# Perceiver layer in float32: the block-diagonal probabilities of self attention spread by two engines instead of one

## The edit

In `diagonal` Pool copies bands 0 and 1 instead of all four. A new `half_diagonal` on ACT copies bands 2 and 3 and counts them on a new semaphore `half_ready`. It stands in ACT's order behind the query copies of groups 1 and 2 of an attention (for groups 0 and 1), and at two places of the drain (for groups 2 and 3). TensorE's `attend_of` waits for both semaphores, as does DVE's transpose before it overwrites a `pr_t`. No arithmetic changes.

```diff
--- before.py
+++ after.py
@@ -299,6 +299,7 @@
         s_free, o_free, diag_zero, diag_ready = sem("s_free"), sem("o_free"), sem("diag_zero"), sem("diag_ready")
         shifted, exp_ready, pt_ready = sem("shifted"), sem("exp_ready"), sem("pt_ready")
         bo_added, z_ready = sem("bo_added"), sem("z_ready")
+        half_ready = sem("half_ready")
         top_ready, top_exp, weight_ready = sem("top_ready"), sem("top_exp"), sem("weight_ready")
         tanh_ready, silu_ready, h_hi, h_lo = sem("tanh_ready"), sem("silu_ready"), sem("h_hi"), sem("h_lo")
         down_half, down_full, down_read = sem("down_half"), sem("down_full"), sem("down_read")
@@ -528,11 +529,11 @@
                 pool.wait_ge(pt_ready, n + 1)
                 wait(pool, at_full, n - 1)
                 pool.drain()
-                for b in range(4):
+                for b in range(2):
                     rows = slice(32 * b, 32 * b + 32)
                     last = pool.tensor_copy(pt_diag[n % 2][rows, :, rows],
                                             pr_t[n % 2][rows].rearrange("p (n i) -> p n i", i=SEQ))
-                    if b < 3:
+                    if b < 1:
                         chain_d.step(last)
                         chain_d.wait()
                 last.then_inc(diag_ready, 1)
@@ -763,6 +764,18 @@
                     act.wait_ge(shifted, n - 8 + 1)
                 act.activation(pr[:], pr[:], ACT.Exp, scale=SCALE).then_inc(exp_ready, 1)
 
+            def half_diagonal(n):
+
+                act.wait_ge(pt_ready, n + 1)
+                wait(act, at_full, n - 1)
+                if n < 2:
+                    act.wait_ge(diag_zero, 4)
+                for b in range(2, 4):
+                    rows = slice(32 * b, 32 * b + 32)
+                    last = act.activation(pt_diag[n % 2][rows, :, rows],
+                                          pr_t[n % 2][rows].rearrange("p (n i) -> p n i", i=SEQ), ACT.Copy)
+                last.then_inc(half_ready, 1)
+
             def high_attend(layer, s, m):
                 n = 4 * ATTENTIONS.index((layer, s)) + m
                 act.wait_ge(at_full, n + 1)
@@ -780,6 +793,8 @@
                     if m >= 3:
                         high_attend(layer, s, m - 3)
                     copy_queries(layer, s, m)
+                    if 1 <= m <= 2:
+                        half_diagonal(first_n + m - 1)
                     if m < 2 and units_here is not None:
                         high_unit(units_here, (m,))
 
@@ -899,11 +914,13 @@
                 n = 4 * ATTENTIONS.index((layer, s)) + 3
                 high_tile(nxt_stage, nxt_s, 0)
                 high_tile(nxt_stage, nxt_s, 1)
+                half_diagonal(n - 1)
                 high_attend(layer, s, 1)
                 exp(n)
                 copy_tokens(nxt_stage, nxt_s, 0)
                 high_attend(layer, s, 2)
                 high_tile(nxt_stage, nxt_s, 2)
+                half_diagonal(n)
                 if ahead is not None:
                     high_unit(ahead, (0,))
                 copy_tokens(nxt_stage, nxt_s, 1)
@@ -926,11 +943,13 @@
             high_tile(2, 0, 0)
             high_tile(2, 0, 1)
             high_attend(1, 1, 1)
+            half_diagonal(14)
             high_unit(10, (1,))
             exp(15)
             high_attend(1, 1, 2)
             high_tile(2, 0, 2)
             high_tile(2, 0, 3)
+            half_diagonal(15)
             high_unit(11, (0,))
             high_attend(1, 1, 3)
             copy_logits(0)
@@ -1144,6 +1163,7 @@
                 chain_r.step(dve.tensor_tensor(flat, flat, r_den[:].unsqueeze(2).to_broadcast([P, 16, SEQ]), ALU.mult))
                 chain_r.wait()
                 wait(dve, diag_ready, n - 1)
+                wait(dve, half_ready, n - 1)
                 dve.transpose(pr_t[n % 2][:], pr[:]).then_inc(pt_ready, 1)
 
             def low_attend(layer, s, m):
@@ -1570,6 +1590,7 @@
             def attend_of(layer, s, m):
                 n = 4 * ATTENTIONS.index((layer, s)) + m
                 pe.wait_ge(diag_ready, n + 1)
+                pe.wait_ge(half_ready, n + 1)
                 wait(pe, o_free, n - 1)
                 for t in range(HT):
                     for a in range(4):
```

## What the kernel has to compute

```
def layernorm(x): return (x - mean(x)) / sqrt(var(x) + 1e-5)      # rows of 512

x = x + xattn(layernorm(x), ctx_768, mask, Wq, Wk, Wv, Wo)        # 257 keys of 384 for each sequence
x = x + attn(layernorm(x), Wq, Wk, Wv, Wo, bo)                    # self attention, 32 tokens a sequence
x = x + ffn_block(x)                                              # causal self attention and a 512-2048-512 MLP

def attn(x, Wq, Wk, Wv, Wo, bo):                                  # 16 heads of 32
    q, k, v = heads(x @ Wq.T), heads(x @ Wk.T), heads(x @ Wv.T)
    s = einsum('bhtd,bhsd->bhts', q, k) / sqrt(32)
    e = exp(s - max(s)); a = e / (sum(e) + 1e-8)
    return merge(einsum('bhts,bhsd->bhtd', a, v)) @ Wo.T + bo

def ffn_block(x):
    x = x + causal_attn(rmsnorm(x, n1_w), qkv_w) @ o_w.T
    h = rmsnorm(x, n2_w)
    w = sum(top2(softmax(h @ gate_w.T))); w = w / (w + 1e-9)
    return x + (silu(h @ up_w.T) @ down_w.T) * w
```

## Where the time went without the edit

| what | us or share |
|---|---|
| median of 3 runs (lowest, highest) | 832.85 (832.59, 833.15) |
| the profiled execution: its time, its span | 834.04, 832.2 |
| TensorE matmul busy | 806.0 (97%) |
| TensorE weight load busy | 640.1 (77%) |
| DVE busy | 421.0 (51%) |
| Pool busy | 363.1 (44%) |
| ACT busy | 319.3 (38%) |
| share of the chain that ended last: TensorE, DVE, DMA | 88%, 5%, 2% |
| granted TensorE clock, mean | 0.998 |
| the copies `pt_diag<-pr_t` on Pool, 64 | 40.0, 0.625 each |

### Profiler output for the unedited kernel

One profiled execution on the slowest core, in us unless ns is written; L12 is line 12 of the kernel. 1 busy time (PEld: TensorE's weight loads), 2 busy tenths in 40 slices (PEclk: granted clock), 3 DMA queues, 4 the chain that ended last, 5 costly groups with the idle time before them and its releaser, 6 DMA issues.

```text
span 832.2 us, 18450 instructions
## 1 busy us (share of the span) xinstructions
PE 806.0 (97%) x7414; PEld 640.1 (77%) x7414; DVE 421.0 (51%) x920; ACT 319.3 (38%) x676; POOL 363.1 (44%) x268
## 2 busy tenths in 40 slices
PE   5979899999999999999999999999998999999998
PEld 4867677777777777777787787877876778888886
DVE  5633444444444444443855587477767763545151
ACT  3223333333333333333436425354263343525140
POOL 2330734443434343446645363634355584335420
PEclk9999999999999999999999999999999999999999
DMA  7203111111111111113220010201102122243301
GB/s 266 97 4 93 50 48 47 47 47 47 47 47 47 47 47 47 47 58 103 76 78 26 27 51 2 77 26 52 51 2 77 62 95 74 99 152 102 102 1 50
DMA packets 21917, 52.42 MB, mean 63 GB/s; under 512 B 3056, under 2 KB 9328, under 8 KB 21744
## 3 DMA queue, kind: packets, MB, share of 16 engines
q1 hardware_dynamic: 21872, 51.79, 19.0%
HBM read 49.61 MB, written 2.16 MB: 62 GB/s over the span
## 4 chain that ended last, share of the span: by engine, by line
PE 88%; DVE 5%; DMA 2%; ACT 1%; issue 1%; POOL 1%; SPq 1%; POOLq 0%; ACTq 0%; DVEq 0%
PE proj L133 22%; PE proj L135 20%; PE proj L134 20%; PE quad L133 4%; PE quad L135 4%; PE quad L134 4%; PE quad L1502 2%; PE quad L1453 2%; PE tr L1485 2%; PE quad L1485 2%; PE quad L1566 1%; PE quad L1576 1%; DMA mask_raw<-in_mask 1%; DMA res<-in_ctx_main 1%; PE tr L1530 1%
## 5 line engine op out<-in xcount | busy, mean ns | idle before, releaser
L503 POOL TENSOR_TENSOR unit_lo<-raw,unit_hi 128x1024 fp32r<-128x1024 f32 x50 | 124.1, 2492 | 111.7 <-ACT unit_hi L728 111.0
L133 PE MATMUL proj<-unit_hi 128*128 128x512 f32 x384 | 158.2, 412 | 5.4 <-DVE unit_lo L1261 3.1
L135 PE MATMUL proj<-unit_hi,unit_lo 128*128 128x512 f32 x384 | 151.5, 394 | 0.0
L134 PE MATMUL proj<-unit_lo,unit_hi 128*128 128x512 f32 x384 | 151.1, 393 | 0.0
L133 PE MATMUL proj<-xt_s_hi,unit_hi 128*128 128x512 f32 x256 | 101.5, 396 | 1.1 <-DVE pr_t L1229 1.1
L134 PE MATMUL proj<-xt_s_lo,unit_hi 128*128 128x512 f32 x256 | 99.8, 390 | 0.0
L135 PE MATMUL proj<-xt_s_hi,unit_lo 128*128 128x512 f32 x256 | 99.7, 389 | 0.0
L133 PEld LDWEIGHTS proj<-unit_hi 128*128 128x128 f32 x384 | 73.0, 190 | 32.6 <-issue 14.8
L135 PEld LDWEIGHTS proj<-unit_hi,unit_lo 128*128 128x128 f32 x384 | 72.8, 190 | 16.2
L134 PEld LDWEIGHTS proj<-unit_lo,unit_hi 128*128 128x128 f32 x384 | 73.2, 191 | 13.4
L690 ACT ACTIVATE probs<-probs,exp_bias 128x257 f32<-128x257 f32 x128 | 63.5, 500 | 30.8 <-DVE exp_bias L997 30.8
(11 more groups left out here) (193 smaller groups left out, 1508.9 us busy)
## 6 DMA issues: line engine op xcount, KB each, us to landing
raw<-in_units SPq DMA_DIRECT2D x50, 512.0 KB, 3.7
res<-in_ctx_main SPq DMA_DIRECT2D x16, 768.0 KB, 4.4
x_raw<-in_x SPq DMA_DIRECT2D x8, 256.0 KB, 5.3
v_last_now<-vlast_scratch SPq DMA_DIRECT2D x64, 32.0 KB, 1.8
res<-in_x SPq DMA_DIRECT2D x2, 1024.0 KB, 6.1
out<-res SPq DMA_DIRECT2D x8, 256.0 KB, 3.3
mask_raw<-in_mask SPq DMA_DIRECT2D x16, 64.2 KB, 4.0
raw<-in_wq SPq DMA_DIRECT2D x1, 1024.0 KB, 10.9
```

The source lines that it names most:

```text
L133: pe.matmul(out, left[0], right[0], start=first, stop=False)
L134: pe.matmul(out, left[0], right[1], start=False, stop=False)
L135: return pe.matmul(out, left[1], right[0], start=False, stop=last)
L503: pool.tensor_tensor(lo[:, at, :], unit_raw[v], hi[:, at, :].bitcast(F32), ALU.subtract).then_inc(unit_ready, 1)
```

## Forecast, written ahead of the run

TensorE was taken to bound the kernel where the change acts. Losses of 1.1, 0.3, 1.5 and 1.3 us sum to 4.2, less about 0.2 for Pool's wait: 4.0 us more, 836.8 us, range 833.2 to 839.2.

## On the chip

New time over old: 1.0065, so slower.

The changed kernel took 838.52 us (median of 4 runs, 836.34 to 839.33) against 832.98 us (832.59 to 833.15) for the kernel before: ratio 1.0065, interval 1.0051 to 1.0079. It is slower by about 5.5 us, 0.65%. The profiled execution took 839.33 us, its span is 837.5 us at a granted clock of 0.998, the same clock as before.

The account below looks back on a forecast made before the run.

Parts of the forecast that it names:

- Nothing to win at the wait for Pool: Self attention stretch, 434 to 660 us: TensorE's only wait for the block-diagonal probabilities is 0.2 us, so fewer Pool copies return almost nothing.
- A half was put at 1.2 us, behind the wait for the transpose: On ACT, in order: two 32x512 copies of about 0.59 us each, 1.2 us together, standing behind the wait for DVE's transpose.
- The third attention: Last query copy ends at about 569.8 instead of 568.27 us, TensorE's last scores wait for it: about 1.5 us lost.
- The walk: Third attention, copy by copy: transpose to 564.4, half to 565.6, last key copy to 568.0, last query copy to 569.8 us.
- The second attention: Loss of 0.3 us by the same walk, as it has no unit copy and a shorter softmax.
- The drains: Stretches behind the attentions: no loss was forecast for them; the walk had TensorE wait at its last scores.
- The first and the fourth: First and fourth attention: losses of 1.1 and 1.3 us, estimated by the same walk as in the third.
- The sum: All four attentions: 4.2 us lost, less about 0.2 us of the wait for Pool, so 4.0 us more.
- The way to the other side: ACT's idle time and the drains' other waits swallow nearly all delays: 833.0 us, not slower; chance of the same 0.22.

## Review

### Why the prediction was right in its direction and short in its size

The prediction gave 836.8 us, with a range of 833.2 to 839.2; the kernel took 838.52 us, 5.5 us more than before, where 4.0 us more was forecast.

**The main cause.** ACT takes its instructions in order. Inside each attention the change puts two halves on it (a half is the two bands of one group that ACT now copies, 1.26 us). A half can't start before DVE has transposed the probabilities, and that is just when ACT is due to copy the next keys. Key copy, exponential and query copy slip, and with the exponential all that DVE does behind it. TensorE, 97% busy and almost without slack, then waits at three places: for a projection bank that the key copy frees (1.6 us in all), for the last query copy (1.9 us), and in the drains behind the attentions for DVE's low part of the next tokens (1.1 us). With the two halves inside the attentions given back to Pool, and the halves in the drains left on ACT, the kernel took 832.41 us, ratio 0.9999 (0.9987 to 1.0012) to the kernel before. The wait at these places without the copies took 833.61 us, and extra copies of the same length without the wait 832.67 us, both not to be told from the kernel before: on ACT it takes both together.

**What stays open.** In these three kernels Pool also had its four bands back for the groups inside the attentions. No kernel was run in which ACT's halves stand inside the attentions and Pool still does its old work, so Pool's part is read from traces alone. In the changed kernel Pool comes sooner to its other operations, and one of them stretches a DVE subtraction in the third attention, by which ACT idles 0.77 us. In the fourth attention ACT doesn't wait for such an instruction ahead of the last scores, and TensorE still loses 0.8 us at the last scores.

**Nothing to win at the wait for Pool: right.** The step was that TensorE waited 0.2 us in all for these probabilities. The wait went to zero. With half of the bands on ACT in the drains alone, where they do no harm, the trace shows TensorE 0.24 us earlier at the product that had waited and 0.4 us earlier at the end of that drain; the times show no gain (ratio 0.9999).

**A half was put at 1.2 us, behind the wait for the transpose: right.** It measured 1.26 us, as two copies of 0.626 us. By the Trainium skill, PSUM — Partial Sum Buffer, section "Engine vs sequencer instructions", the queues of ScalarE, VectorE and GpSimdE are strict FIFO, first in, first out. The trace agrees: in all eight places the key copy started without a gap behind the half or the unit copy, and nowhere waited for TensorE's result.

**The third attention: 1.5 us forecast, 1.4 measured, in part by luck.** The prediction walked through ACT's copies one by one, put the last query copy 1.5 us later, and had TensorE's last scores wait for it. Without the 3.26 us that had piled up ahead of this attention, the copy ended 1.6 us later. But two misses cancelled on the way. The walk had the transpose end at 564.4 us and the last key copy at 568.0; less the 3.26 us they ended at 563.6 and 567.3. It had set the transpose of the group before at about 556.2 us, where the trace of the kernel before has 555.8, and it left DVE's scaling of the probabilities as it was, which took 0.69 us instead of 1.10. Then ACT idled 0.77 us for a DVE subtraction that Pool's unit operation (it makes the low part of a weight unit) held up, and the walk had no term for that. The changed kernel:

```profile
568.39 2.40 POOL L504 TENSOR_TENSOR unit_lo<-raw,unit_hi 128x1024 fp32r<-128x1024 f32 x1
568.63 0.69 DVE L1148 TENSOR_REDUCE r_row_max<-pr 128x16 f32<-128x512 f32 x1
569.35 1.99 DVE L1150 TENSOR_TENSOR pr<-pr,r_row_max 128x512 f32<-128x512 f32 x1
571.37 0.63 ACT L765 ACTIVATE pr<-pr 128x512 f32<-128x512 f32 x1 [0.77 <-DVE pr L1150]
...
573.21 1.03 PE L1586 MATMUL quad<-k_diag,q_rt 128*32 128x128 f32 x29 [0.69 <-issue]
```

The same subtraction and the same Pool operation in the kernel before:

```profile
565.33 0.88 DVE L1131 TENSOR_TENSOR pr<-pr,r_row_max 128x512 f32<-128x512 f32 x1
565.75 2.71 POOL L503 TENSOR_TENSOR unit_lo<-raw,unit_hi 128x1024 fp32r<-128x1024 f32 x1
```

The subtraction takes 1.99 us instead of 0.88 (0.69 where Pool does nothing beside it), and ends 0.55 us after Pool's unit operation. With two bands fewer Pool comes to that operation sooner, ahead of the subtraction and not behind it. The reduction with one input, under the same Pool operation, keeps its 0.69 us. With a subtraction of 0.88 us ACT would not have idled, and the query copy would have been some 0.8 us late instead of 1.6, by an estimate from these rows.

**The second attention: the step that failed.** It was sized at 0.3 us, because it has no unit copy and a shorter softmax, and it lost 1.6 us: 0.8 us up to the last scores, and 0.8 us more in the drain, where TensorE waited for DVE's low part of the next tokens. The timeline of the kernel before, then of the changed kernel:

```profile
501.61 2.40 ACT L750 ACTIVATE k_diag<-proj 32x512 f32<-32x512 f32 x4 [1.62 <-PE proj L135]
```

```profile
503.75 1.26 ACT L775 ACTIVATE pt_diag<-pr_t 32x512 f32<-32x512 f32 x2 [2.10 <-DVE pr_t L1167]
505.04 2.39 ACT L751 ACTIVATE k_diag<-proj 32x512 f32<-32x512 f32 x4
507.45 0.63 ACT L765 ACTIVATE pr<-pr 128x512 f32<-128x512 f32 x1
...
507.48 0.50 PE L133 MATMUL proj<-xt_s_hi,unit_hi 128*128 128x512 f32 x1 [0.29 <-ACT k_diag L751]
```

The stage was 1.66 us late, so the key copy would have started at 503.27 us. The half starts only at 503.75, since in this attention DVE still has the rows of the next layer norm ahead of its first softmax and the transpose comes late. The key copy slips by 1.77 us, more than the 1.43 us that half and unit copy together cost in the first attention. What keeps DVE, in the kernel before:

```profile
495.07 1.77 DVE L1098 SCALAR_TENSOR_TENSOR v_tok<-res,r_mean_var,n_all 128x512 f32<-128x512 f32 x1
496.88 0.49 DVE L1101 TENSOR_SCALAR v_tok<-v_tok,r_root 128x512 f32<-128x512 f32 x1
497.28 0.68 DVE L1120 TENSOR_REDUCE r_row_max<-quad 128x16 f32<-128x512 f32 x1
```

The softmax (L1120) begins when those rows are done, 2.5 us after its scores started at 494.8 us; in the first attention it was 1.1 us. What decides is not how long the softmax takes but how close its end comes to the next key copy, and that was not looked up in this attention's own rows.

**The drains: a second step that failed.** The walk let TensorE lose time only ahead of its last scores. It had no term for what DVE, made late by the exponential, does to TensorE behind them. In the first drain TensorE lost 0.5 us there and in the second 0.8 us; over all four drains it was 1.1 us net.

**The first and the fourth: 1.1 us forecast, 1.0 measured; 1.3 forecast, 0.6 measured.** The first came out near by luck: at the last scores, where the walk had the loss, it was 0.5 us, and the other 0.5 us came in the drain. In the fourth the last scores are 0.8 us later, and a little is won back at a later wait. (ACT has a unit copy there too, between the last key copy and the exponential.) One reason for the smaller loss can be read from the transpose ahead of the second half: it came 0.37 us earlier in its stage, as DVE's scaling of the probabilities ahead of it took 0.69 us instead of 1.24 us. The forecast took DVE's times over unchanged.

**The sum.** By attention it forecast 1.1, 0.3, 1.5 and 1.3 us, together 4.2, and the trace shows 1.0, 1.6, 1.4 and 0.6, together 4.6 us. At the last scores alone it was 0.5, 0.8, 1.5 and 0.8 us, together 3.6: the total came as near as it did because the drains, which had no term, added 1.1 us. The rest up to the 5.5 us of the medians lies within what the stage before 434 us varies from run to run.

**The way to the other side** was that idle time of ACT swallows the delays (833.0 us). It does so for the wait alone and for the copies alone, but not for copies that hang on the wait.

### What to carry to other kernels

Moving work to an engine with 60% idle time says nothing on its cost: ask for the earliest start of the work (what it waits for) and the latest end that its place in the order allows, and compare the two with the idle gap there, stage by stage. An instruction that waits for a late result belongs behind the work of the same engine whose input is ready before it: with ACT copying its bands for 12 of 16 groups, none of them right ahead of the next key copy inside an attention, the kernel took 833.96 us (ratio 1.0007, interval 0.9995 to 1.0018), and the two halves ahead of the key copies made it 838.52 us. Follow a delay past the next wait, too: here 1.1 of 4.6 us came in through DVE, behind the products that wait for ACT. Where the consumer waited 0.2 us in all for the product, the faster producer gave back some 0.4 us in a trace and nothing that the times show.

### What the runs showed of the hardware

SBUF is the on-chip memory that the engines share. Pool's unit operation (two inputs, 2.40 us) stretched a DVE subtraction of two SBUF inputs, begun 0.96 us after it, to 1.99 us, where it takes 0.69 us alone, and left a reduction of one input at 0.69 us. By the Trainium skill, SBUF — State Buffer, section "Who interferes with whom", a DVE instruction with two SBUF inputs contends with a GpSimd instruction that reads SBUF, and the one that was issued first blocks the other. The trace agrees with both: the subtraction ended 0.55 us after Pool's operation. Where the subtraction had begun 0.42 us ahead of Pool, it took only 0.88 us, and Pool's operation 2.71 us instead of 2.40. A DVE instruction with a single small SBUF input, on 128x16 elements, was held up as well: 1.59 us instead of 0.17, to the end of Pool's operation. So the moment at which Pool is free isn't neutral for DVE even where nobody waits for Pool.

The profiles of the eight kernels, with the same instructions up to 434 us, reached that point with up to 2.3 us between them, at granted clocks of 0.994 to 0.998. A difference of 1 us in one profile is no finding in this kernel unless it arises inside the changed stage.
